# ScalarE's row fetches in a two-layer graph kernel: three moved ahead of the second sort, one chunk per tile added in layer two

**Profiler page.** How to read it: one execution, slowest core, us unless ns; L and a number is a source line. 1 busy time by engine, 2 the same in 40 slices (tenths; PEclk the granted TensorE clock), 3 DMA queues, 4 the chain that set the end, 5 groups by cost and what they waited for, 6 DMA issues and landing times. The chain is left out here.

```text
span 8273.6 us, 168885 instructions
## 1 busy us (share of the span) xinstructions
PE 4796.1 (58%) x16160; PEld 3612.6 (44%) x16161; DVE 5179.4 (63%) x19010; ACT 1206.1 (15%) x3996; POOL 6118.1 (74%) x6415
## 2 busy tenths in 40 slices
PE   3374766765665766676615645645654654664666
PEld 3253555444444444454404434434443443543444
DVE  7668787687587587564625645645654654654668
ACT  2000000000000000000403113213212312311324
POOL 6767777777777777777677777777777777777775
PEclk7575655665555555565755555555555555555555
DMA  4212222222222222222422222222222222222232
GB/s 139 56 45 57 56 57 55 56 57 55 56 56 55 55 54 55 56 55 55 111 51 56 56 57 56 56 57 56 56 57 56 56 57 56 56 57 56 56 73 73
DMA packets 377960, 496.23 MB, mean 60 GB/s; under 512 B 145213, under 2 KB 275774, under 8 KB 376858
## 3 DMA queue, kind: packets, MB, share of 16 engines
q0 software_dynamic: 201696, 410.15, 20.6%
q1 hardware_dynamic: 142328, 68.72, 3.1%
q10 hardware_dynamic: 33090, 9.64, 0.5%
HBM read 456.75 MB, written 31.19 MB: 59 GB/s over the span
## 5 line engine op out<-in xcount | busy, mean ns | idle before, releaser
L613 POOL DMA_INDIRECT ring<-yt,gidx x3028 | 2897.2, 957 | 978.2 <-issue 487.3
L1680 POOL DMA_INDIRECT ring<-hx,gidx x3077 | 2911.7, 946 | 941.5 <-issue 719.6
L1284 PE MATMUL ps_bank<-ring,oh 128*128 x7980 | 2309.4, 437 | 1070.9 <-DVE y L1015 428.8
L1284 PEld LDWEIGHTS ps_bank<-ring,oh 128*128 128x128 f32 x7980 | 1756.8, 286 | 1622.0 <-issue 1566.0
L1868 PE MATMUL ps_a<-ring,oh 128*128 x6444 | 2000.9, 489 | 350.7 <-DVE oh L2121 200.5
L1868 PEld LDWEIGHTS ps_a<-ring,oh 128*128 128x128 f32 x6444 | 1591.5, 308 | 760.1 <-issue 588.0
L1015 DVE TENSOR_TENSOR y<-y,ps_bank 128x128 f32 x3990 | 1147.2, 288 | 767.4 <-PE ps_bank L1284 669.6
L1008 DVE TENSOR_SCALAR oh<-iota_row,dloc 128x128 f32<-128x128 f32 x3990 | 1228.5, 310 | 253.6 <-PE ps_bank L1284 161.6
L2121 DVE TENSOR_SCALAR oh<-iota_row,dloc 128x128 f32<-128x128 f32 x3222 | 1030.6, 320 | 271.9 <-PE ps_a L1868 212.0
L2128 DVE SCALAR_TENSOR_TENSOR acc<-acc,fade,ps_a 128x130 f32 x3152 | 1102.9, 350 | 149.5 <-PE ps_a L1868 18.4
L1740 ACT ACTIVATE ring<-ring,wcol 128x129 f32<-128x129 f32 x3125 | 918.2, 389 | 0.8
(11 more groups left out here) (287 smaller groups left out, 2133.4 us busy)
## 6 DMA issues: line engine op xcount, KB each, us to landing
ring<-yt SPq DMA_DIRECT2D x6208, 0.5 KB
ring<-yt ACTq DMA_DIRECT2D x6208, 0.5 KB
ring<-hx SPq DMA_DIRECT2D x6144, 0.5 KB
ring<-hx,gidx POOLq DMA_INDIRECT x3077
ring<-yt,gidx POOLq DMA_INDIRECT x3028
hx<-ring SPq DMA_DIRECT2D x25, 260.0 KB, 3.6
ring<-hx SPq DMA_DIRECT2D x25, 260.0 KB, 2.9
yt<-y SPq DMA_DIRECT2D x25, 256.0 KB, 2.6
```

Of the source, the lines that this page charges most:

```text
L613: pool.indirect_dma_start(ring[:, c % RING0, :], None, yt, bass.IndirectOffsetOnAxis(gidx[:, k % 2, at:at + 1], 0)).then_inc(s_get[c % LAN ...
L1284: pe.matmul(ps_a[u % BUF0][:, :], oh[:, u % BUF0, :], ring[:, bass.ds(slot, 1), :].rearrange("p o f -> p (o f)"), start=True, stop=True).t ...
L1680: pool.indirect_dma_start(ring[:, (c + OFF) % RING, :], None, hx, bass.IndirectOffsetOnAxis(gidx[:, t % 2, r:r + 1], 0)).then_inc(s_gath[n ...
```

**Starting point.**

| what | value |
|---|---|
| median of 3 runs | 8277.68 us (8275.47 to 8278.98) |
| the profiled execution | 8275.34 us, span 8273.6 us |
| GpSimd busy | 6118.1 us (74%) |
| VectorE busy | 5179.4 us (63%) |
| TensorE matmul busy | 4796.1 us (58%) |
| ScalarE busy | 1206.1 us (15%) |
| DMA | 496.23 MB, mean 60 GB/s |

**Computes.**

```python
x = layernorm(x + L0(x)); x = layernorm(x + L1(x))
# L0: xl = x @ W + b; out[row] += deg^-1/2[row] * deg^-1/2[col] * xl[col]   (row = src, col = dst, and loops)
# L1: h = x @ W; e = leaky_relu(a_s[src] + a_d[dst]); alpha = softmax of e over the edges of each dst
#     out[dst] += alpha * h[src]; out += bias
```

**Change tried.** In layer one `order_of` gets a second argument: in ScalarE's queue the fetches of the first three chunks aside come ahead of the copies for the second sort, while SyncE's order stays. In layer two `SIDE` goes from 2 to 3; SyncE still fetches two chunks of each tile (`BY_SP`), and ScalarE fetches the third chunk of tile t + 1 behind its weighting of tile t and ahead of `convert` and `indices`. GpSimd skips three chunks of each tile instead of two, and TensorE waits for three.

```diff
-        def order_of(others):
+        def order_of(others, early):
-            items = [(max(consumed(c - RING0) if c >= RING0 else 0, sorted_at(k)) + 24, 1, n)
+            items = [(max(consumed(c - RING0) if c >= RING0 else 0, sorted_at(k)) + (24 if n >= early else -1), 1, n)
                      for n, (k, c) in enumerate(ASIDE)]
...
-                    for rows, n in order_of(loads):
+                    for rows, n in order_of(loads, 0):
...
-                    for rows, n in order_of(turns):
+                    for rows, n in order_of(turns, 3):
...
-        SIDE = 2
+        SIDE, BY_SP = 3, 2
...
+        s_aidx1 = sem("s_aidx1")
...
+            side_idx2 = side_idx[96:97, :]
...
-                            sp.wait_ge(s_mm, max(1, START[t] + SIDE - 1 - RING + NB))
-                            for k in range(SIDE):
+                            sp.wait_ge(s_mm, max(1, START[t] + BY_SP - 1 - RING + NB))
+                            for k in range(BY_SP):
                                 beside(t, k)
...
+                    def beside(t):
+                        c = START[t] + BY_SP
+                        act.dma_start(side_idx2[0:1, :], src[c * P:(c + 1) * P].rearrange("(o l) -> o l", o=1)
+                                      ).then_inc(s_aidx1, 16)
+                        act.wait_ge(s_aidx1, 16 * t)
+                        act.wait_ge(s_mm, max(1, c - RING + NB))
+                        for r in range(0, P, U1):
+                            nodes = nc.values_load_multi_w_load_instructions(
+                                side_idx2[0:1, r:r + U1], engines=[mybir.EngineType.Activation], min_val=0, max_val=N - 1,
+                                skip_runtime_bounds_check_because="they are numbers of nodes")[1]
+                            for u in range(U1):
+                                act.dma_start(ring[r + u:r + u + 1, SLOT[t] + BY_SP, :], hx[bass.ds(nodes[u], 1), :]
+                                              ).then_inc(s_side[2 * BY_SP + t % 2], 16)
+
                     for t in range(2):
                         convert(t)
                         indices(t)
...
+                        if t + 1 < TILES:
+                            beside(t + 1)
                         if t + 2 < TILES:
                             convert(t + 2)
                             indices(t + 2)
```

More of the change, by code:

```diff
@@ L1610, in beside @@
                         sp.dma_start(side_idx[0:1, :], src[c * P:(c + 1) * P].rearrange("(o l) -> o l", o=1)).then_inc(s_sidx, 16)
-                        sp.wait_ge(s_sidx, 16 * ((t - 1) * SIDE + k + 1))
+                        sp.wait_ge(s_sidx, 16 * ((t - 1) * BY_SP + k + 1))
                         for r in range(0, P, U1):
```

**Predicted.** The prediction took GpSimd to bound both layers where the change acts. From 8277.7 us it subtracted 39 for layer one and 28.5 for layer two, giving 8210 us, with 8199 to 8236 in 8 of 10 cases.

**After the run.** The kernel now needs 0.73% less time.

| | before | after |
|---|---|---|
| median | 8276.58 us (8275.41 to 8278.98, 4 runs) | 8216.33 us (8214.51 to 8217.72, 4 runs) |
| ratio | | 0.9927 (95% interval 0.9914 to 0.9939) |
| the profiled execution's span | 8273.6 us | 8212.7 us |
| first gather of layer one | 166.2 us | 165.6 us |
| last gather of layer one | 4026.6 us | 3984.3 us |

The kernel is 60.3 us faster. The lower half of the table, from the two traces, says where: layer two begins 41.4 us earlier, its last gather comes 69.1 us earlier, but the last tile's softmax only 60.2 us. So in these two traces layer one gave 41.4 us, the gathers of layer two 27.7 us, and 8.9 us were given back between the last gather and the softmax behind it. Gathers are given by their start.

A forecast was written before the change was run, and what follows sets the result against it.

The forecast's parts named there:

- the short last tile: End of layer two: the last tile has less room for ScalarE's fetch and may give back 1 to 3 us.
- ScalarE's rows pace TensorE, GpSimd pays once: Layer one, first 128 chunks: TensorE's waits about 45 us; GpSimd's 40.93 us for ring slots vanish but for a few: 38 to 41.
- three fetches just fit into ScalarE's idle 103 us: Layer one, ahead of the second sort: three fetches of some 32.5 us fit 103.29 us idle; sort delayed 0 to 2 us.
- 24 gathers of 1.25 us saved: Layer two, from tile 1 on: 24 tiles give one GpSimd gather each to ScalarE, 24 x 1.25 = 30 us.
- ScalarE's rows are absorbed: Layer two: 128 rows done 61 to 62 us after 5961.72; TensorE held about 8 us, within 46.43 us idle for gathers.
- strongest way to a slower kernel: Layer two: row issues near 0.9 us each, preparation some 19 us after gathers in 23 tiles, about 8645 us; slower: chance 0.05.

**Why the prediction was right.**

The forecast was 8210 us with a range of 8199 to 8236; measured were 8216.33 us, down from 8276.58, a ratio of 0.9927 (0.9914 to 0.9939). Direction and range held, and so did the mechanism of the gain in both layers. One term of the sum, what the short last tile gives back, was 6 to 8 us too small, and its cause was a queue that the forecast did not look at.

**The main cause.** Two thirds of the gain come from layer one and one third from layer two. With the early fetches of layer one alone the kernel took 8236.95 us, 39.7 faster; with the third chunk of layer two alone 8256.37 us, 20.3 faster; the sum, 60.0 us, is what both give together (60.3). Layer one gains because GpSimd no longer stands for 40.93 us, waiting for ring slots; layer two because GpSimd, which bounds it, issues 24 gathers fewer at 1.25 us each, less about 9 us that SyncE's queue holds back at the end.

**Layer one: ScalarE's rows pace TensorE, GpSimd pays once, 38 to 41 us.** Right. Before, TensorE waited four times for ScalarE's rows, 12.45, 11.89, 10.76 and 11.05 us, 46.2 us together (the forecast's estimate was 45), and GpSimd stood once, for 40.93 us, because TensorE had not freed ring slots. All five waits are gone, and layer two starts 41.4 us earlier. That the chain of fetches is the cause, and not the single waits of 11 to 12 us, was shown with one fetch ahead instead of three: one fetch of some 32.7 us took 30 us off GpSimd's wait (10.95 us left), and the time was 8225.26 us. Had each fetch taken away only its own wait, some 29 us would have been left. That three fetches just fit into ScalarE's idle 103 us ahead of the second sort was right too: the third ended at 263.6 us, two microseconds before the copy was due, and the sort was not delayed.

**Layer two: 24 gathers of 1.25 us saved, 30 us.** Right within what one trace can tell: the stretch from first to last gather shrank by 27.7 us in the changed kernel and by 29.2 us with this part alone. The Trainium skill, in "DMA: Bandwidth & Descriptors", section "Issuing engines are not separate DMA queues", says that DMAs of all issuing engines interleave on the same 16 DMA engines, and that spreading them saves issue time only. The traces agree that what was won is time of the issuing engine, 1.25 us of GpSimd a gather, while a gather itself takes as long as before (946 ns before, 947 after) beside the added rows; that the DMAs share the 16 engines is not tested here. The section calls that issue time usually small beside the transfer; here it was the limit, since from 4400 to 7800 us the DMA engines were busy for 25% of the time before and 26 to 27% after, while GpSimd went from one gather to the next with 0.30 us between them.

**ScalarE's rows are absorbed: done 61 to 62 us behind the weighting, TensorE held about 8 us out of 46 us of idle time.** Right inside the tiles, and a little on the safe side. The 128 rows took 59.65 us, in the tile looked at, and TensorE was held for 5.49 us there, 127.1 us in 23 tiles (5.5 each), while 911.4 us of waiting for gathers were left in them. The forecast's strongest way to a slower kernel was rows at 0.9 us each; they took 0.47. At the end of layer two the hold did cost something, as the next point shows.

**The short last tile gives back 1 to 3 us.** Here the size failed: it gave back about 9. The estimate named only the small room for ScalarE's rows in that tile, and no measured line stood behind its 1 to 3 us; the rows came in time (7976.2 us, where the softmax began at 7989.38). It left out SyncE, which fetches two chunks of that tile in a fixed 127 to 128 us and only then issues the slot and block tables of the window behind it; VectorE has to locate that window ahead of the last softmax. Before the change these tables were issued 0.4 us behind the start of the last gather, and already then the last softmax waited for what hangs on them and not for a gather, so there was no slack: every microsecond that GpSimd gained beyond SyncE was lost there. Now they are 9.4 us behind, and VectorE's wait for them grew from 3.39 to 10.94 us. With one chunk less for SyncE in the last tile alone the tables came 20.5 us earlier, the wait vanished, and the kernel took 8207.97 us, 8.4 less than the changed kernel. Of SyncE's lateness 5.2 us come from the very hold that was called absorbed: TensorE, kept waiting by ScalarE's conversion, prepares late, and SyncE's loads for the next tile wait for that preparation. With ScalarE's rows of the last tile but one taken out, those loads came 5.2 us sooner in SyncE's queue and VectorE's wait was 4.15 us. The rest of the 9.0 us fits the gathers saved in the last two tiles (2.5 us), which SyncE's fixed time doesn't follow, and about 1 us of longer waits for indices in SyncE's queue; no run separates these two.

**The sum.** Forecast were 39 us for layer one and 28.5 for layer two; measured 39.7 to 41.4 and 19 to 20.3. Some 1 to 2 us more from layer one covered part of what layer two lacked, so the total of 8210 us is 6 us off where layer two's term is 8 to 10 us off.

**What to carry to other kernels.**

Work moved off the bounding engine pays in full only as long as every other queue has slack of its own: list for each queue what it must have issued by the end of the stage, the tables and loads of the next stage too, and not just the data of this one. A delay that is "absorbed" before one wait can still reach the end through another engine that waits for the same step. And when a chain of fetches paces a consumer, count how much earlier its last element comes, not how many waits go away.

**What the runs showed of the hardware.**

- Row fetches whose addresses are read into registers took 0.45 to 0.47 us each on ScalarE (28.9 to 29.4 us for 64, 59.65 us for 128) and 0.49 us on SyncE (62.2 to 62.5 us for 128). The two did so at the same time: SyncE's 128 rows from 5888.24 on took 62.2 us with ScalarE issuing beside it, as before the change (62.2 and 62.5).
- ScalarE issued the DMA for its indices at 5905.19, while eleven of its activations were still to run (3.32 us from 5905.36). So the 3.1 us until the first row passed beside the end of the weighting: the rows started at 5908.30, before the last activation had ended at 5908.68. The forecast had added about 3 us for the indices behind the weighting.
- Times of two chips can differ: the kernel before took 8276.63 us (13 runs, 8274.5 to 8280.2) on one chip and 8286.17 us on the one where the last tile but one gave its third chunk back to GpSimd (eight of nine runs at 8285.7 to 8289.4, one at 8272.7). There the median gather took 947 ns instead of 944, and layer one's gathers 3826.2 us from first to last start, against 3818.7 in the changed kernel's trace; the two kernels are the same in layer one.
